# Last dense stage on pairs of tiles, without the clamp and without GpSimd, and two changed context attentions

**Profile.** How to read it: one execution, slowest core, us unless ns; L and a number is a source line. 1 busy time by engine, 2 the same in 40 slices (tenths; PEclk the granted TensorE clock), 3 DMA queues, 4 the chain that set the end, 5 groups by cost and what they waited for, 6 DMA issues and landing times. The chain is left out here.

```text
span 3573.4 us, 39110 instructions
## 1 busy us (share of the span) xinstructions
PE 2477.6 (69%) x13923; PEld 1588.1 (44%) x13923; DVE 1813.0 (51%) x4540; ACT 916.6 (26%) x1695; POOL 882.4 (25%) x829
## 2 busy tenths in 40 slices
PE   6777399797776537627773556777777766787765
PEld 4535188444434316513441324666666544253222
DVE  4634100347446502244746576655566455265887
ACT  0221122201413101111132233433334332212323
POOL 1100100130000060151000004777777700100332
PEclk9998599889988668757996587998989887899777
DMA  6300245250030025424001005222222200000000
GB/s 159 112 11 18 77 150 188 74 108 5 21 75 21 16 96 192 153 77 95 6 20 59 0 0 141 56 57 55 53 58 59 54 29 0 24 1 1 0 0 24
DMA packets 116665, 209.35 MB, mean 59 GB/s; under 512 B 38438, under 2 KB 67878, under 8 KB 112912
## 3 DMA queue, kind: packets, MB, share of 16 engines
q1 hardware_dynamic: 63344, 102.69, 10.6%
q0 software_dynamic: 53152, 104.45, 9.9%
HBM read 240.40 MB, written 49.09 MB: 81 GB/s over the span
## 5 line engine op out<-in xcount | busy, mean ns | idle before, releaser
L2632 POOL DMA_INDIRECT L2f_G<-in_L2f_table,L2f_idx x512 | 524.5, 1024 | 233.3 <-issue 155.1
L2689 PE MATMUL psum<-L2f_G,L2f_diag 128*128 128x256 f32 x1024 | 303.3, 462 | 171.4 <-ACT L2f_diag L2759 171.3
L2689 PEld LDWEIGHTS psum<-L2f_G,L2f_diag 128*128 128x128 f32 x1024 | 235.4, 235 | 236.9 <-ACT L2f_diag L2759 194.5
L2867 DVE CUSTOM_DVE_ANT_0 L2f_junk<-L2f_G,L2f_X 128x256 bf16<-128x256 f32 x512 | 182.7, 421 | 252.8 <-DMA L2f_G<-in_L2f_table,L2f_idx 252.7
L2759 ACT ACTIVATE L2f_diag<-const,L2f_actd 128x128 f32<-128x128 f32 x528 | 161.2, 388 | 24.4 <-DVE L2f_actd L2881 24.4
L1588 PE MATMUL psum<-L3f_h,weights 128*128 128x512 f32 x128 | 101.4, 945 | 73.2 <-DVE L3f_h L1637 73.2
L953 PE MATMUL psum<-constb 128*128 128x256 bf16 x512 | 82.8, 287 | 83.4 <-ACT L1a_PT L1116 24.3
L2322 POOL DMA_INDIRECT slots_x<-L1f_rows,L1f_put x64 | 61.7, 963 | 249.8 <-ACT L1f_rows L2364 230.9
L2666 PE MATMUL psum<-xT,L2f_mw 128*128 128x256 f32 x512 | 121.7, 381 | 0.0
L1432 PE MATMUL psum<-L0f_xeT,L0f_we 128*128 128x256 f32 x480 | 109.0, 386 | 0.9 <-DVE L0f_xeT L1467 0.9
L2511 POOL DMA_INDIRECT L1f_g<-slots_y,L1f_get x64 | 61.9, 967 | 190.1 <-ACTq L2506 170.9
(11 more groups left out here) (669 smaller groups left out, 5334.8 us busy)
## 6 DMA issues: line engine op xcount, KB each, us to landing
L1f_we<-in_L1f_w SPq DMA_DIRECT2D x32, 384.0 KB, 3.6
slots_x<-zeros POOLq DMA_DIRECT2D x16, 512.0 KB, 11.6
L1f_xe<-slots_x SPq DMA_DIRECT2D x32, 256.0 KB, 3.8
slots_y<-L1f_ye SPq DMA_DIRECT2D x32, 256.0 KB, 2.3
L2f_G<-in_L2f_table,L2f_idx POOLq DMA_INDIRECT x512, 2.8
L2x_wb<-in_L2x_w SPq DMA_DIRECT2D x1, 4096.0 KB, 12.0
L0f_xe<-slots_x SPq DMA_DIRECT2D x15, 256.0 KB, 8.5
slots_y<-L0f_ye SPq DMA_DIRECT2D x15, 256.0 KB, 8.7
```

Source lines behind the costliest of these rows:

```text
L2632: nc.gpsimd.indirect_dma_start(out=G[:, h, k, :], out_offset=None, in_=ins["L2f_table"], in_offset=bass.IndirectOffsetOnAxis(ap=IDX[:, t, ...
L2689: mm = nc.tensor.matmul(ps[:, MIX_BANK + t % 2, 0:D], diag[:, i % 2, k, :], row[:, D:2 * D], start=(h == 0 and k == 0), stop=(h == HEADS - ...
L2867: e = V.tensor_tensor_reduce(out=junk[:, k, :], in0=row[:, 0:D], in1=X[:, t % 3, :], scale=1.0, scalar=0.0, op0=ALU.mult, op1=ALU.add, acc ...
```

**Old kernel.**

- three runs, median (lowest to highest): 3569.27 us (3564.9 to 3576.07)
- profiled execution, its own time: 3575.23 us
- its span: 3573.4 us
- mean granted TensorE clock: 0.833
- TensorE matmuls busy: 2477.6 us (69%)
- VectorE busy: 1813.0 us (51%)
- ScalarE busy: 916.6 us (26%)
- GpSimd busy: 882.4 us (25%)

**Reference program.**

```python
def _L0_xattn_ref(...):      # one head of 256, 120 context rows as keys; no output projection
    out = softmax(q @ k.T * 256 ** -0.5) @ v

def _L3_xattn_ref(...):      # 8 heads of 64, 120 context rows as keys
    out = (softmax(q @ k.T * 64 ** -0.5) @ v) @ Wo + bo

def _L3_ffn_ref(x, w1, b1, w2, b2):          # 256 -> 1024 -> 256
    h = fix(x @ w1 + b1)                     # fix: round to multiples of 2**-8
    # GELU, linear between 33 exact points on [-4, 4]; 0 below, identity above; then fix
    h = fix(pwlin_gelu(h))
    return fix(h @ w2 + b2)
```

**Change tried.** In the last dense stage an operation covers two hidden tiles, 128 x 1,024. The clamp to [-4, 4] and the part above 4 are left out: the GELU is taken at the ends of a segment wherever it lies. VectorE takes over the difference of the ends and GpSimd has no tile to work on; the accumulators of the second matmul have two buffers, ScalarE adds the output bias, and the loop of passes is unrolled. In the last attention (L3x) ScalarE inverts the sums as exp(-ln(sum)), and VectorE refines them by one Newton step. The first attention (L0x) no longer shares that scheme. It goes batch by batch: GpSimd copies a batch's queries and keys, the softmax runs along the free axis with its sums accumulated by the exponential, the reciprocal is of 128 x 2 numbers, TensorE turns the probabilities and, at the end, the result.

The narrow attention (L3x):

```diff
-                    def divide(u):
-
-                        dve.wait_ge(s["av_done"].sem, s["av_done"].at(u + 1))
-                        link(nc.vector.reciprocal(DN[:, :], ps[:, 6, :]))
...
-                            g = parts[0][1]
-                            out = AT[:, g:g + 2, b * SEQ:(b + 1) * SEQ]
-                            nc.vector.tensor_tensor(out, ps[:, 4, :].rearrange("p (g q) -> p g q", g=2),
-                                                    DN[:, :].rearrange("p (g q) -> p g q", g=2), ALU.mult).then_inc(s["at_done"].sem, 1)
...
+                        def invert(u):
+                            act.wait_ge(s["av_done"].sem, s["av_done"].at(u + 1))
+                            if u >= 2:
+                                act.wait_ge(s["at_done"].sem, s["at_done"].at(u - 1))
+                            nc.scalar.activation(inv[:, u % 2, :], ps[:, 6, :], ACT.Ln).then_inc(s["ln_ready"].sem, 1)
+                            act.wait_ge(s["ln_ready"].sem, s["ln_ready"].at(u + 1))
+                            nc.scalar.activation(inv[:, u % 2, :], inv[:, u % 2, :], ACT.Exp, scale=-1.0).then_inc(s["inverted"].sem, 1)
+                        nc.scalar.preload_act_table_set("natural_log_exp_and_others")
+                        act.wait_ge(s["mt_copied"].sem, s["mt_copied"].at(1))
+                        copy_maxima(0)
+                        for u in range(NU):
+                            act.wait_ge(s["st_done"].sem, s["st_done"].at(u + 1))
+                            if u >= 2:
+                                act.wait_ge(s["av_done"].sem, s["av_done"].at(u - 1))
+                            nc.scalar.activation(PT[0:CTX, u % 2, :, :], ps[0:CTX, 2:4, 0:2 * SEQ], ACT.Exp, scale=scale)\
...
+                            if u + 1 < NU:
+                                copy_maxima(u + 1)
+                            if u:
+                                invert(u - 1)
+                        invert(NU - 1)
...
+                        def divide(u):
+                            b, half = units[u]
+                            guess = inv[:, u % 2, :]
+                            dve.wait_ge(s["inverted"].sem, s["inverted"].at(u + 1))
+                            link(nc.vector.tensor_tensor(cor[:, :], ps[:, 6, :], guess, ALU.mult))
+                            link(nc.vector.scalar_tensor_tensor(cor[:, :], cor[:, :], -2.0, guess, ALU.add, ALU.mult))
+                            nc.vector.scalar_tensor_tensor(AT[:, 2 * half:2 * half + 2, b * SEQ:(b + 1) * SEQ],
+                                                           ps[:, 4, :].rearrange("p (g q) -> p g q", g=2), -1.0,
+                                                           cor[:, :].rearrange("p (g q) -> p g q", g=2), ALU.mult, ALU.mult)\
+                                .then_inc(s["at_done"].sem, 1)
```

The wide attention (L0x) after the change, where NH = U = heads = 1, G = CT = 2, DV = 256, KTOK = CTX = KN = 120, and no mask applies:

```diff
+                        with pool.Fori(0, B // 2) as n:
+                            for h in range(2):
+                                b = 2 * n + h
+                                pool.wait_ge(s["scores"].sem, s["scores"].at((h - 1) * U, n, UP))
+                                nc.gpsimd.tensor_copy(Qc[:, h, :, :], Q[:, :, bass.ds(b * SEQ, SEQ)])
+                                last = nc.gpsimd.tensor_copy(Kc[:, h, :, :], K[:, :, bass.ds(b * KTOK, KTOK)])
+                                last.then_inc(s["xs_ready"].sem, 1)
...
+                        def scores(m, h, u, v):
...
+                                pe.wait_ge(s["xs_ready"].sem, s["xs_ready"].at(h + 1, m, 2))
...
+                                for qt in range(2):
+                                    k0, k1 = (qt * P, qt * P + P) if same else (0, (qt + 1) * P) if causal else (0, CTX)
+                                    for g in range(G) if wide else (head_rows(u, i)[1],):
...
+                                        mm = nc.tensor.matmul(ps[:, bank, first[qt]:first[qt] + k1 - k0],
+                                                              Qc[rows, h, g, qt * P:qt * P + P], Kc[rows, h, g, k0:k1],
...
+                            mm.then_inc(s["scores"].sem, 1)
+                        def turn(n, h, u, v):
+                            pe.wait_ge(s["probs"].sem, s["probs"].at(v + 1, n, UP))
+                            pe.wait_ge(s["evac_a"].sem, s["evac_a"].at(v, n, UP))
...
+                            for i, qt, col, vt, slot in blocks():
+                                mm = nc.tensor.transpose(ps[0:KN, 4 + i, slot * P:slot * P + P],
+                                                         Pr[:, v % 2, i, first[qt] + col:first[qt] + col + KN], c.ident[:, :])
+                            mm.then_inc(s["turned"].sem, 1)
+                        def mix_values(n, h, u, v):
...
+                                pe.wait_ge(s["at_evac"].sem, s["at_evac"].at(h, n, 2))
+                            pe.wait_ge(s["evac_a"].sem, s["evac_a"].at(v + 1, n, UP))
...
+                            for i, qt, col, vt, slot in blocks():
...
+                                tl = tiles(qt)
+                                mm = nc.tensor.matmul(ps[:, 6 + qt, hh * hd:(hh + 1) * hd], PT[0:KN, v % 2, i, slot, :],
+                                                      V[0:KN, bass.ds((2 * n + h) * VT + vt, 1), hh * hd:(hh + 1) * hd]
+                                                      .rearrange("p a d -> p (a d)"),
...
+                            mm.then_inc(s["mixed"].sem, 1)
+                        def outputs(n, h):
+                            pe.wait_ge(s["normed"].sem, s["normed"].at(2 * h + 2, n, 4))
+                            for qt in range(2):
+                                for t in range(CT):
+                                    mm = nc.tensor.transpose(ps[:, 6 + t // 2, (t % 2) * SEQ + qt * P:(t % 2) * SEQ + qt * P + P],
+                                                             A[:, qt, t * P:(t + 1) * P], c.ident[:, :])
+                            mm.then_inc(s["at_ready"].sem, 1)
+                        def body(n):
+                            for h, u, v in pair_units():
+                                turn(n, h, u, v)
+                                nxt = later(n, v, 2)
+                                if nxt:
+                                    scores(*nxt)
+                                mix_values(n, h, u, v)
...
+                                    outputs(n, h)
+                        scores(0, 0, 0, 0)
+                        scores(0, 1 // U, 1 % U, 1)
+                        loop(pe, body)
...
+                        def exps(m, h, u, v):
+                            act.wait_ge(s["negmax"].sem, s["negmax"].at(v + 1, m, UP))
+                            act.wait_ge(s["turned"].sem, s["turned"].at(v - 1, m, UP))
...
+                                for qt in range(2):
+                                    at = slice(first[qt], first[qt] + width[qt])
...
+                                    e = nc.scalar.activation(Pr[:, v % 2, i, at], ps[:, 2 * (v % 2) + i, at], ACT.Exp,
+                                                             bias=nm[:, v % 2, i, qt:qt + 1], scale=scale,
+                                                             accum_out=rs[:, h, qt, hh:hh + 1])
+                            e.then_inc(s["probs"].sem, 1)
+                        def body(n):
+                            for h, u, v in pair_units():
+                                nxt = later(n, v, 1)
+                                if nxt:
+                                    exps(*nxt)
...
+                                    b = 2 * n + h
+                                    act.wait_ge(s["at_ready"].sem, s["at_ready"].at(h + 1, n, 2))
+                                    at = ps[:, 6:6 + CT // 2, :].rearrange("p n (t q) -> p (n t) q", q=SEQ)
...
+                                        e = nc.scalar.copy(AT[:, :, bass.ds(b * SEQ, SEQ)], at)
+                                    e.then_inc(s["at_evac"].sem, 1)
+                        exps(0, 0, 0, 0)
+                        loop(act, body)
...
+                                e = nc.vector.tensor_reduce(mx[:, v % 2, :, :], ps[:, k:k + NH, 0:SC]
+                                                            .rearrange("p h (q n) -> p h q n", n=nkc), AX.X, ALU.max)
+                            e.then_inc(s["maxed"].sem, 1)
+                            dve.wait_ge(s["maxed"].sem, s["maxed"].at(v + 1, m, UP))
+                            nc.vector.tensor_scalar(nm[:, v % 2, :, :], mx[:, v % 2, :, :], -scale, None, ALU.mult)\
+                                .then_inc(s["negmax"].sem, 1)
+                        def body(n):
+                            for h, u, v in pair_units():
+                                dve.wait_ge(s["turned"].sem, s["turned"].at(v + 1, n, UP))
+                                dve.wait_ge(s["mixed"].sem, s["mixed"].at(v - 1, n, UP))
+                                nc.vector.tensor_copy(PT[0:KN, v % 2, 0, :, :], ps[0:KN, 4, 0:NS * P]
```

(155 more changed lines are left out.)

376 lines of the change are left out of this document (188 added, 188 removed).

**After the run.** Change in run time: -2.7%.

The changed kernel takes 3473.11 us (median of 8 runs, 3466.74 to 3480.38) against 3568.61 us (8 runs) beside it: ratio 0.9729, 95% interval 0.9711 to 0.9746, 96 us less. The profiled execution's span is 3476.6 us.

A forecast was written before the change was run, and what follows sets the result against it. VectorE was taken to limit each pass of the last dense stage. Terms of -100 (dense stage), +2 (last attention) and -5 (first attention) summed to -103 us, giving 3,466 us, range 3,450 to 3,482.

The forecast's parts named there:

- -100 us for the dense stage: Last dense stage: two tiles at once would bring 233 us in four passes to 133 us, 100 us less.
- -5 for the first attention: First context attention: one batch at a time through transposes, taken at 3.7 us; about 5 us less, loosely known.
- +2 for the last: Last context attention: about 0.2 us longer a unit, 3 us in 16, less 1 in the drain: plus 2 us.
- VectorE's addition of 1.77 us per 512 columns: Last dense stage: addition beside GpSimd takes 1.77 us, against 1.23 us for twice the columns when GpSimd is quiet.
- The VectorE sum of a pair: Last dense stage: 3 x 0.69 + 4 x 1.23 + 7 gaps of 0.04 = 7.3 us a pair, instead of 12.5.
- the 8 us between passes: Last dense stage before the change: VectorE idles some 8 us between passes, for the last matmuls.
- TensorE's need: Last dense stage: eight matmuls a pair need 3.5 to 7.5 us, close to VectorE when slow; may cost a few us.
- The 133 us of the forecast: Last dense stage after: sixteen pairs 116 us, outputs 4 x 2.0 = 8, start and tail about 9.
- its 233 us for before: Last dense stage before: four passes of 512 tokens, 58.3 us apart, 233 us in all.
- TensorE's slower rate: Last dense stage: four matmuls take 3.78 us at this rate; TensorE then close to VectorE, perhaps costing a few us.
- the 8.5 us of the forecast: First context attention before the change: a unit of two batches every 8.5 us.
- the new chain 0.2 us a unit longer: Last context attention: maxima copy, logarithm, exponential and three VectorE operations replace the 3.36 us reciprocal; about 0.2 us longer a unit.

**Why the prediction was right, and where it was off.**

The forecast was 3,466 us (3,450 to 3,482), 103 us less; measured were 3473.11 us, 96 less. The outcome's main cause is VectorE's work in the last dense stage. The stage's length fell from 238.8 to 147.4 us (-91.4), and VectorE's busy time in it from 206.6 to 118.5 us (-88.1), while its idle time hardly changed (32.2 and 28.9). The two rows are that stage before and after; VectorE is the third busy time:

```profile
3303.20:3542.00 238.80, 159.19 (x256) 57.94 (x256) 206.59 (x277) 72.12 (x104) 93.82 (x66) 0.74 0.00 0
3297.00:3444.40 147.40, 122.62 (x256) 50.90 (x256) 118.48 (x121) 59.45 (x73) 0.13 (x2) 0.93 0.00 0
```

The two attentions, with the dense stage left as before, gave 11 us.

That the sum came so close is in part luck. It was -100 us for the dense stage, -5 for the first attention and +2 for the last; measured were -91.4, -9.4 and -1.3. What the dense stage fell short by, the attentions made up.

**What the parts are worth.** Four parts of the change in the dense stage, each done or undone alone, measured by the stage's length:

| part | us |
|---|---|
| GpSimd out: its two operations moved to VectorE in the kernel before | -21.3 |
| clamp and part above 4 out: put back into the changed kernel | -33.3 |
| next pass not held up by the outputs: held up again in the changed kernel | -26.5 |
| two tiles an operation: one tile again in the changed kernel | -13.3 |

They add up to 94, near the 91.4, but this is no proof, since they were measured from two different kernels. The third above all is not time that the kernel before had lost: there VectorE waited for the last matmuls of a pass 16.3 us in four times, and after the change 5.2 us in one, 11 us less. The 26.5 us are what the old order of the outputs costs once the tiles are faster.

**GpSimd cost VectorE more than it carried.** The forecast read VectorE's addition of 1.77 us per 512 columns as held up by GpSimd, and this was right: with GpSimd's two operations on VectorE, the addition took 0.69, the rounding behind it 0.43 instead of 1.37, and a tile 5.69 us instead of 6.25. The trace of before shows how, in one tile:

```profile
3382.85 1.26 POOL L1567 TENSOR_TENSOR L3f_g<-L3f_g 128x512 f32<-128x512 f32 x1 [3.32 <-ACT L3f_g L1608]
3382.89 1.77 DVE L1636 TENSOR_TENSOR L3f_fr<-L3f_fr,L3f_g 128x512 f32<-128x512 f32 x1
3384.07 1.71 POOL L1570 TENSOR_TENSOR L3f_g<-L3f_g 128x512 f32<-128x512 f32 x1
...
3384.69 1.37 DVE L1637 TENSOR_SCALAR L3f_h<-L3f_fr 128x512 f32<-128x512 f32 x1
```

They take turns. VectorE's addition is issued 0.04 us after GpSimd's first operation and ends at 3384.66 us, 0.55 us after that one ends at 3384.11. GpSimd's second operation ends at 3385.78, 1.12 us after the addition. VectorE's rounding ends at 3386.06, 0.28 us after that. Each of the three ends after the one before it by its undisturbed time (0.69, 1.26 and 0.43 us) less 0.14 or 0.15. This is what the Trainium skill says in "SBUF — State Buffer", section "Who interferes with whom": a pair of ports is shared as an exclusive lock, and the second to issue blocks until the first is done. By that rule, the trace agrees.

**The VectorE sum of a pair was right** (7.3 us forecast; 7.1 where it doesn't wait). One reading beside it was not: of the 8 us between passes that the forecast called idle, 3.6 are VectorE's own work on the results (at the first border it waits 4.85 and 0.42 us). The sum doesn't rest on it.

**The step that failed is TensorE's need, and with it the wait that VectorE has for it.** The forecast had eight matmuls a pair, 3.5 us at the faster rate, "close to VectorE when slow". The program issues eight, but in the profile each float32 matmul of 512 columns shows as two records (128 records for the 64 matmuls of the second layer), and at full clock the records start 0.43 us apart. A pair is 16 records, 6.9 us at full clock, 0.2 us under VectorE's 7.1. So a matmul queued in the wrong place reaches VectorE at once: the first matmul of a later pair stood behind the second matmul of this one, and VectorE waited 12.3 us for biases beyond the start of the stage. With that matmul issued one pair earlier, the waits, start included, fell from 19.4 to 7.8 us and the stage by 12.3 us to 135.1. This term is more than the 8.6 us by which the stage missed its forecast (-100, measured -91.4); the rest of the sum was some 4 us too cautious. The 133 us of the forecast can't be set beside the 147.4 directly, since its 233 us for before are four passes and leave out 5.6 us from the last product of the norm on, which the 238.8 and 147.4 hold. The Trainium skill states in "FP8 and Floating Point Precision", section "TensorE Precision Notes", that true FP32 makes four passes through the array; the trace shows two records a matmul, and can't show how many passes stand in a record.

**TensorE's slower rate did cost a few us.** The forecast allowed for it without a term. Before, TensorE's granted clock in the stage was 0.74, with TensorE idle for 73.2 us ahead of the second layer's matmuls; after, with 21.2 us of that, it was 0.93, so most of it ran at 2.4 GHz. But two of VectorE's six later waits follow stretches in which part ran at 1.2 GHz. The first of them:

```profile
3316.68 6.47 PE L1789 MATMUL psum<-L3f_h,weights 128*128 128x512 f32 x8 [6.01 <-DVE L3f_h L1860]
3322.99 3.60 PE L1777 MATMUL psum<-xT,weights 128*128 128x512 f32 x8
3326.42 3.60 PE L1789 MATMUL psum<-L3f_h,weights 128*128 128x512 f32 x8
3326.62 1.27 ACT L1810 ACTIVATE L3f_y<-psum,weights 128x512 f32<-128x512 f32 x2 [11.35 <-PE psum L1777]
...
3327.92 0.69 DVE L1845 TENSOR_SCALAR L3f_xq<-L3f_y 128x1024 f32<-128x1024 f32 x1 [4.20 <-ACT L3f_y L1810]
```

The clock in this stretch and in the second one:

```profile
3316.60:3323.00 6.40, 6.32 (x9) 2.72 (x10) 6.22 (x7) 0.00 (x0) 0.00 (x0) 0.56 0.00 0
3375.60:3380.90 5.30, 5.23 (x8) 2.22 (x9) 5.13 (x7) 1.50 (x2) 0.00 (x0) 0.68 0.00 0
```

TensorE had been idle for 6.0 us, then eight records took 6.3 us instead of 3.4 at a clock of 0.56, and VectorE waited 4.20 us; the second time it had been idle for 1.95 us, eight took 5.2 us at 0.68, and VectorE waited 3.13. Behind matmuls at full clock it waited 1.4 us each of three times; the sixth wait, 0.75 us, is at the start of the stage. So of the 12.3 us about 4.5 are the slower rate, and the others the order at full clock. With the matmul issued earlier both are gone (clock 0.97), so what the earlier matmul would give at an unchanged clock is not shown.

**The first attention** gained 9.4 us where 5 were forecast, and not where the forecast had it. Its batch was forecast at 3.7 us and measured at 3.78, but this is no faster than before: two batches took 7.6 us at full clock there as well, and the 8.5 us of the forecast hold one slow unit. From the first to the last output before took 25.4 us, after 26.2. The gain lies ahead of the first output: from the first score matmul on TensorE (before) or the first copy on GpSimd (after) to that output it took 19.6 and 9.9 us, with units half as large.

**The last attention** was forecast 2 us longer and came out 1.3 shorter. The forecast made the new chain 0.2 us a unit longer. From the start of the matmuls of the sums to the end of the unit's last product both took 5.18 us: the logarithm takes 0.59 us, the exponential 0.63, and they with three products of 0.69 stand in for 3.36 + 0.69. Nor was the reciprocal what ended last in a unit of before:

```profile
3188.12 1.02 ACT L607 ACTIVATE L3x_PT<-psum 120x1024 f32<-120x1024 f32 x1 [2.44 <-PE psum L548]
3188.32 0.69 DVE L638 TENSOR_TENSOR L3x_AT<-psum,L3x_DN 128x512 f32<-128x512 f32 x1
...
3189.16 1.08 PE L567 MATMUL psum<-L3x_PT,L3x_V 120*64 120x256 f32 x8 [1.08 <-ACT L3x_PT L607]
```

The next matmuls of the values wait for the exponential, which ends at 3189.14, 0.13 us after VectorE's product; after the change the two are 0.14 us apart. VectorE's busy time in the stage fell from 93.4 to 61.9 us, which bought nothing there, since the path through the exponential stayed. Where the 1.3 us come from was not followed.

**What to carry to other kernels.**

Before giving work to GpSimd beside VectorE, look for VectorE operations whose duration depends on whether GpSimd is running; if so, count what the wait costs, as moving the work back can be faster on the busiest engine. Count TensorE by records times the measured time of a record, and put a matmul that feeds the limiting engine ahead of one that waits for it. An engine's busy time falling by a third in a stage is worth nothing when the chain through the stage keeps its length.

**What the runs showed that I had not expected.**

The mixture-of-experts stage of the second layer, which no kernel here changes, varied by 20 us between executions. From the last product of the norm before it to that of its own, the profiled runs had 406.6 us (before), 409.7 (changed), 389.5 (attentions alone), 394.0 (VectorE for GpSimd), 401.1 (clamp back), 393.7 (matmul earlier), 403.0 (single tiles) and 398.8 (outputs before the next pass). What inside that stage varies was not followed.

It is why whole-kernel times couldn't resolve a 13 us effect that the stage's own length gave to within a microsecond of the forecast. They differ from the stages to one side. By the ratios, moving GpSimd's work gave 34 us (stage: 21.3), the clamp cost 24 (33.3), the earlier matmul gave 18 (12.3), single tiles cost 0 (13.3) and the outputs before the next pass 20 (26.5). In the profiled runs of these five the mixture-of-experts stage was 7 to 16 us shorter than in the kernel that each is compared with, which fits, but whether it was so in the other runs is not shown.
